# Logits, weight splits, queries and the last sums put in other places in a mix-and-experts block

## The edit

The logits are computed with the tokens in rows: eight small matmuls of 16 columns per batch write straight to the layout that the routing reads, without the copies out (ScalarE) and the second small matmuls; VectorE adds two halves instead, and the scale of the logits is applied only to the second largest. Matmuls that only kept TensorE busy are gone. The subtractions that give the low part of the input weights move from VectorE to GpSimd, which normalises 7 tiles instead of 10 (ScalarE 9 instead of 6). VectorE normalises batches 5 and 7 instead of 3, 5 and 7. The slots are computed from PSUM without a copy, and the first scatters wait for the first choice of slots only. ScalarE makes the norms of batch 0 before it copies queries out. The queries of batches 6 and 7 are projected after the first two jobs of the loop, not between the projections. At the end the sums run one piece ahead instead of three, and the last two tiles are pieces of their own.

```diff
-POOL_TILES = 10
-
-DVE_BATCHES = (3, 5, 7)
+POOL_TILES = 7
+
+DVE_BATCHES = (5, 7)
+
+LATE_GROUP = B // 2 - 1
...
+PIECES = [slice(t, t + 2) for t in range(0, NT - 2, 2)] + [slice(t, t + 1) for t in (NT - 2, NT - 1)]
...
+        def query_bank(g, m):
+
+            return bank[1 + 2 * m] if g == LATE_GROUP else bank[4 + m]
...
+            for k in range(KD):
+                pool.wait_ge(s_wh, k + 1)
+                pool.tensor_tensor(win_l[:, k, :], winf[:, k, :], win_h[:, k, :].bitcast(F32),
+                                   ALU.subtract).then_inc(s_wl, 1)
...
+            pool.wait_ge(s_slots, 1)
             for t in range(NT):
                 scatter(0, t)
+            pool.wait_ge(s_slots, 2)
...
-            normalise(4); normalise(5)
+            for t in range(4, 8):
+                normalise(t)
             turned_high(2)
             normalise(8); normalise(9)
             turned_high(3)
-            logits_out(0)
+            normalise(12); normalise(13)
             turned_high(4)
-            normalise(12); normalise(13)
             high_weights(0)
             turned_high(5)
             high_weights(1)
-            logits_out(1)
             turned_high(6)
             turned_high(7)
...
-            act.activation(rt[:, 7, :], rt[:, 2, :], ACT.Exp).then_inc(s_ex, 1)
+            act.activation(rt[:, 7, :], rt[:, 6, :], ACT.Exp).then_inc(s_ex, 1)
             act.activation(unused[:, 2:3], ones[:, 0:1], ACT.Sqrt)
+            copy_right(0)
             high_part(0, 0)
-            copy_right(0)
-            queries_out(0, 0)
             norms(0)
-            queries_out(0, 1)
             high_part(0, 1)
-            queries_out(1, 0)
-            queries_out(1, 1)
-            queries_out(2, 0)
-            queries_out(2, 1)
+            for g in range(2):
+                queries_out(g, 0)
+                queries_out(g, 1)
...
                 if b == 1:
+                    queries_out(2, 0)
+                    queries_out(2, 1)
                     high_part(0, 2)
                     high_part(0, 3)
-                    queries_out(3, 0)
                 if b == 2:
-                    queries_out(3, 1)
                     high_part(0, 4)
                     high_part(0, 5)
...
+                if j == 2:
+                    queries_out(LATE_GROUP, 0)
                 hidden(j, u)
+                if j == 2:
+                    queries_out(LATE_GROUP, 1)
                 if u == 0:
...
-            def logits(q):
-
-                if q == 0:
+            def logits(b):
+
+                if b == 0:
                     pe.wait_ge(s_wgl, 1)
-                first, many = LOGITS[q][0], len(LOGITS[q])
-                pe.wait_ge(s_hTl, first + many)
-                if logit_bank(q) is bank[6]:
-                    past(pe, s_lT, q)
-
-                o = logit_bank(q)[:, 0:many * S]
-                tokens = [[a[:, first:first + many, :, k, :] for k in range(KD)] for a in (hT_h, hT_l)]
-                pe.matmul(o[0:2 * E, :], wg[:, 0, :], tokens[0][0], start=True, stop=False)
-                for k in range(KD):
-                    pe.matmul(o[0:E, :], wg_h[:, k, :], tokens[1][k], start=False, stop=False)
-                pe.matmul(o[0:2 * E, :], wg[:, 1, :], tokens[0][1], start=False, stop=True).then_inc(s_logit, 1)
-
-            def logit_rows(q):
-                pe.wait_ge(s_lT, q + 1)
-
-                for t in range(TPB * LOGITS[q][0], TPB * (LOGITS[q][-1] + 1)):
-                    ins = pe.matmul(bank[7][:, t * E:(t + 1) * E], lT[:, t * P:(t + 1) * P],
-                                    cst[0:2 * E, C_BOTH:C_BOTH + E], start=True, stop=True)
-                ins.then_inc(s_rows, 1)
+                pe.wait_ge(s_hTh, b + 1)
+                pe.wait_ge(s_hTl, b + 1)
+                for u in range(TPB):
+                    t = TPB * b + u
+                    for i, a in enumerate((hT_h, hT_l)):
+                        for k in range(KD):
+                            ins = pe.matmul(bank[7][:, 2 * E * t:2 * E * (t + 1)], a[:, b, u, k, :], wg[:, k, :],
+                                            start=(i + k == 0), stop=(i + k == KD))
+                ins.then_inc(s_logit, 1)
...
-            turn_h(2)
-            logits(0)
-            turn_h(3)
+                turn_h(part + 1)
+                logits(part - 1)
+
...
-            turn_h(4)
-            keep_warm(bank[5][:, 0:P], 4)
-            logits(1)
-            turn_h(5)
-            logit_rows(0)
-            turn_h(6)
-            turn_h(7)
-            logits(2)
-            logit_rows(1)
-            logits(3)
-            pe.wait_ge(s_wf, 1)
-            keep_warm(bank[4][:, 0:P], 2)
-            logits(4)
-            logit_rows(2)
-            logit_rows(3)
-            logit_rows(4)
+            for b in range(2, B - 2):
+                turn_h(b + 2)
+                logits(b)
+            logits(B - 2)
+            logits(B - 1)
             pe.wait_ge(s_wl, KD)
...
+                    if late:
+
+                        pe.wait_ge(s_qc, KD * (LATE_GROUP + 1))
...
-            queries(3, 0)
-
-            pe.wait_ge(s_ranks, 1)
+
+            pe.wait_ge(s_slots, 1)
             mix(0)
             project(3)
-            queries(3, 1)
             mix(1)
...
-            with pe.Fori(0, (JOBS - 3) // 2) as i:
+            def two_blocks(i, late=False):
                 this, nxt = from_carried()
                 for u in range(2):
-                    this, nxt = nxt, job_step(2 * i + u, u, this, nxt, turned=i + 1)
+                    this, nxt = nxt, job_step(2 * i + u, u, this, nxt, turned=i + 1, late=late and u == 0)
                 for r, v in zip(carried, (this, nxt)):
                     pe.reg_mov(r, v)
+
+            two_blocks(0)
+
+            wait(pe, s_sil, 2)
+            wait(pe, s_hid, 2)
+            queries(LATE_GROUP, 0)
+            queries(LATE_GROUP, 1)
+            two_blocks(1, late=True)
+            with pe.Fori(2, (JOBS - 3) // 2) as i:
+                two_blocks(i)
...
-            def low_weights(k):
-                dve.wait_ge(s_wh, k + 1)
-                dve.tensor_tensor(win_l[:, k, :], winf[:, k, :], win_h[:, k, :].bitcast(F32),
-                                  ALU.subtract).then_inc(s_wl, 1)
...
             moments(3)
-            normalise(3)
             moments(4)
             turned_low(2)
+            turned_low(3)
             whole_weights()
-            turned_low(3)
             normalise(5)
             turned_low(4)
             normalise(7)
-            low_weights(0)
-            turned_low(5)
-            low_weights(1)
-            turned_low(6)
-            turned_low(7)
+            for b in range(5, B):
+                turned_low(b)
...
-                dve.wait_ge(s_rows, len(LOGITS))
-                dve.wait_ge(s_dev, 1)
-                link(dve.tensor_tensor(et(lgs[:, :]), bank[7][:, 0:ET].rearrange("p (t e) -> p e t", e=E),
-                                       bc(dev2[:, :], NT), ALU.mult))
+                dve.wait_ge(s_logit, B)
+                both_parts = bank[7][:, 0:2 * ET].rearrange("p (t n e) -> p n e t", n=2, e=E)
+                link(dve.tensor_copy(et(tmp[:, :]), both_parts[:, 1, :, :]))
+                link(dve.tensor_tensor(et(lgs[:, :]), both_parts[:, 0, :, :], et(tmp[:, :]), ALU.add))
...
+                dve.tensor_reduce(m2, te(slot[:, :]), AX_X, ALU.max).then_inc(s_below, 1)
+                dve.wait_ge(s_below, 1)
+
+                dve.wait_ge(s_dev, 1)
+                dve.tensor_tensor(rt[:, 6, :], m2, dev2[:, :], ALU.mult).then_inc(s_second, 1)
...
-            def ranks_out():
+            def slots():
+
                 dve.wait_ge(s_pos, 1)
-                dve.tensor_copy(ranks[:, :], bank[7][:, 0:ET + E]).then_inc(s_ranks, 1)
-
-            def slots():
-
-                dve.wait_ge(s_ranks, 1)
-                count = ranks[:, ET:ET + E]
+                count = bank[7][:, ET:ET + E]
                 link(dve.tensor_tensor(et(tmp[:, :]), count.rearrange("p (e a) -> p e a", a=1).broadcast_to([P, E, NT]),
                                        et(cst[:, C_GRID:C_GRID + ET]), ALU.is_gt))
                 link(dve.tensor_reduce(nblk[:, :], et(tmp[:, :]), AX_X, ALU.add))
                 link(dve.tensor_tensor_scan(blk_end[:, :], ones[:, 0:E], nblk[:, :], 0.0, ALU.mult, ALU.add))
                 link(dve.tensor_tensor(blk_beg[:, :], blk_end[:, :], nblk[:, :], ALU.subtract))
-                link(dve.tensor_scalar(blk_beg[:, :], blk_beg[:, :], float(P), None, ALU.mult))
-                link(dve.tensor_tensor(et(slot[:, :]), et(ranks[:, 0:ET]),
-                                       blk_beg[:, :].rearrange("p (e a) -> p e a", a=1).broadcast_to([P, E, NT]), ALU.add))
+                link(dve.scalar_tensor_tensor(
+                    et(slot[:, :]), blk_beg[:, :].rearrange("p (e a) -> p e a", a=1).broadcast_to([P, E, NT]), float(P),
+                    et(bank[7][:, 0:ET]), ALU.mult, ALU.add))
```

(108 more changed lines are left out.)

1 line of the change is left out of this document (removed).

## The computation

```python
xn = layernorm(x)                                  # x: 8 x 256 x 256
h = layernorm(xn, ln_w, ln_b)
Q, K, V = split(h @ W_in + b_in)
Q, K = rope_half(Q), rope_half(K)
A = sum(K / norm(K) * V, axis=-2)                  # one row per batch
s = (A[:, None, :] * Q) @ W_out + b_out + xn
logits = xn @ gate_weight.T                        # 2048 x 8
top_v, top_i = top_k(softmax(logits), 2); top_v /= top_v.sum(-1)
y = sum_e w[e] * ((silu(xn @ gate[e].T) * (xn @ up[e].T)) @ down[e].T)
out = x + s * silu(y)
```

## The kernel as it stood

| what | value |
|---|---|
| median time of three runs | 289.75 us (289.11 to 291.24) |
| profiled execution: its own time / its span | 289.25 us / 287.4 us |
| TensorE matmul busy | 273.0 us (95%) |
| VectorE / ScalarE / GpSimd busy | 163.5 / 134.3 / 195.3 us |
| TensorE busy in 0 to 30 us, mean granted clock | 25.66 us, 0.89 |
| TensorE busy in 30 to 68.3 us, granted clock | 37.67 us, 1.00 |
| TensorE busy in 68.3 to 88.2 us, granted clock | 17.01 us, 0.91 |
| TensorE busy in 88.2 to 258 us, granted clock | 169.80 us, 1.00 |
| TensorE busy in 258 to 287.4 us, granted clock | 22.81 us, 0.97 |
| one scatter (L478) on GpSimd, and the gap before the next | 0.96 to 1.0 us, 0.30 us |
| one projection group of 6 matmuls of 512 columns (L896) | 1.4 us from start to start |
| rank matmuls (L950), start, after project(0) and project(1) from 30.02 us | 35.74 us |
| VectorE subtraction of a 128x768 weight half (L1124) | 0.95 us |
| GpSimd subtraction, 128x2048 (L522) | mean 4.62 us |
| VectorE at the end: sum of 2 tiles (L1373), multiplication (L1386), addition (L1388) | 0.68 or 0.69 us each |
| ScalarE at the end: SiLU of 2 tiles (L791) | 0.63 us |

### Profiler output for the unedited kernel

One profiled execution on the slowest core, in us unless ns is written; L12 is line 12 of the kernel. 1 busy time (PEld: TensorE's weight loads), 2 busy tenths in 40 slices (PEclk: granted clock), 3 DMA queues, 4 the chain that ended last, 5 costly groups with the idle time before them and its releaser, 6 DMA issues.

```text
span 287.4 us, 6367 instructions
## 1 busy us (share of the span) xinstructions
PE 273.0 (95%) x1704; PEld 240.1 (84%) x1705; DVE 163.5 (57%) x405; ACT 134.3 (47%) x299; POOL 195.3 (68%) x175
## 2 busy tenths in 40 slices
PE   7789999998898999999999999999999999999991
PEld 7457989987796898989898888888888989898990
DVE  3696794997374766666666343343334333434876
ACT  3556956657734645464545343434343434332320
POOL 3879937777788698099699099359329507777750
PEclk9689999999899999999999999999999999999998
DMA  6999999367326437216417316645821124545564
GB/s 202 388 362 350 356 385 343 111 236 247 133 85 216 154 73 247 69 57 203 129 57 238 95 56 213 192 131 168 267 98 57 40 61 144 165 117 140 166 184 146
DMA packets 33922, 50.88 MB, mean 177 GB/s; under 512 B 3057, under 2 KB 29425, under 8 KB 32882
## 3 DMA queue, kind: packets, MB, share of 16 engines
q1 hardware_dynamic: 28816, 32.52, 34.5%
q0 software_dynamic: 4800, 18.09, 20.4%
q10 hardware_dynamic: 290, 0.08, 0.1%
HBM read 28.48 MB, written 22.21 MB: 176 GB/s over the span
## 4 chain that ended last, share of the span: by engine, by line
PE 72%; POOL 11%; DVE 6%; issue 5%; DMA 3%; ACT 1%; SPq 0%; POOLq 0%; DVEq 0%; ACTq 0%
PE bank L969 35%; PE bank L991 18%; POOL rows L478 10%; PE bank L978 5%; PE bank L931 3%; PE bank L942 3%; DMA rows<-xn,slots_i 2%; PE bank L864 2%; PE bank L934 2%; PE bank L842 1%; PE bank L818 1%; DMA xs<-in_x 1%; DVE st_gu L1386 1%; ACT work_j L586 1%; DMA xg<-rows 1%
## 5 line engine op out<-in xcount | busy, mean ns | idle before, releaser
L969 PE MATMUL bank<-gu_h,parts_j 128*128 x312 | 102.4, 409 | 0.0
L969 PEld LDWEIGHTS bank<-gu_h,parts_j 128*128 128x128 f32 x312 | 56.4, 191 | 10.8 <-issue 0.2
L969 PE MATMUL bank<-gu_l,parts_j 128*128 x156 | 62.1, 398 | 0.0
L1315 DVE TENSOR_TENSOR parts_j<-bank,parts_j 128x512 fp32r<-128x512 f32 x39 | 27.0, 692 | 56.3 <-ACT parts_j L732 56.3
L991 PE MATMUL bank<-dn_h,parts_j 128*128 x312 | 56.6, 279 | 0.3 <-DVE parts_j L1315 0.3
L991 PEld LDWEIGHTS bank<-dn_h,parts_j 128*128 128x128 f32 x312 | 50.2, 188 | 4.0 <-issue 0.5
L737 ACT ACTIVATE work_j<-bank 128x256 f32<-128x256 f32 x39 | 15.0, 384 | 78.4 <-PE bank L991 78.4
L1309 DVE SCALAR_TENSOR_TENSOR work_j<-bank,wrow,work_j 128x512 f32<-128x512 f32 x39 | 29.3, 751 | 38.5 <-PE bank L969 38.5
L504 POOL TENSOR_TENSOR gu_h<-st_gu,ones 128x2048 fp32r<-128x2048 f32 x6 | 21.6, 3599 | 36.0 <-PE bank L991 36.0
L991 PE MATMUL bank<-dn_l,parts_j 128*128 x156 | 43.7, 280 | 0.0
L478 POOL DMA_INDIRECT rows<-xn,slots_i x32 | 31.3, 980 | 13.5 <-issue 12.5
(11 more groups left out here) (172 smaller groups left out, 476.0 us busy)
## 6 DMA issues: line engine op xcount, KB each, us to landing
st_gu<-in_w_gu POOLq DMA_DIRECT2D x6, 1024.0 KB, 5.3
rows<-parts_j SPq DMA_DIRECT2D x1, 5304.0 KB, 27.2
xg<-rows SPq DMA_DIRECT2D x39, 136.0 KB, 2.2
given<-parts_j SPq DMA_DIRECT2D x1, 4992.0 KB, 22.5
given<-work_j SPq DMA_DIRECT2D x39, 128.0 KB, 1.8
work_j<-in_w_dn POOLq DMA_DIRECT2D x6, 512.0 KB, 4.3
st_gu<-in_w_gu SPq DMA_DIRECT2D x2, 1024.0 KB, 9.3
work_a<-in_x SPq DMA_DIRECT2D x4, 512.0 KB, 4.2
```

What stands on the lines that cost most here:

```text
L969: ins = pe.matmul(bank[2 * up + u][:, :], a[:, u, k, :], c, start=(n == 0), stop=(n == 3 * KD - 1))
L1315: dve.tensor_tensor(dT_l[:, u, :, :], bank[4][:, :], dT_h[:, u, :, :].bitcast(F32), ALU.subtract).then_inc(s_dT, 1)
```

## On the chip

Slower: a run takes 1.8% more time than it did.

The changed kernel took 295.55 us (median of four runs, 295.31 to 295.76) against 290.31 us for the kernel before on the same chip (289.11 to 291.24). The ratio is 1.0183, 95% interval [1.0139, 1.0226]: 1.8% slower.

What follows compares the result with a forecast made beforehand. Outside the TensorE-bound job loop, GpSimd's 32 scatters and the arithmetic behind the last gathers were taken to set the time. From 289.75 us, 3.0 in front and 2.2 at the end came off: 284.5 us, range 281.8 to 287.4.

Steps and rivals of the forecast that it cites:

- The front: Before the job loop: first scatter about 38.5 us instead of 41.53, 3.0 us earlier, which moves the loop.
- two projected batches: Ahead of the rank matmuls: the batches take 5.7 us, so the rank matmuls come near 33.4 us instead of 35.7.
- The order of dependences: In front: logits, GpSimd's weight subtractions, projection, rank matmuls, slots, then scatters, all needed by job 4's rows.
- the slots: Behind the rank matmuls: lose a copy and two small operations, about 0.7 us, and come near 37 us.
- 32 scatters at 1.26 us each: GpSimd in the kernel before: scatters begin at 41.53 us and end near 84 us; job 4's rows need all.
- a projection start of 27.5 us: In front: projection starts when GpSimd's weight subtractions end, near 27.5 us, 2.3 us earlier.
- The way to the other side: Clock halves as projection starts: 5.7 us becomes about 11, time near 291 us; slower by over 1% had 0.03.
- The queries moved behind job 1: In the job loop: two query groups, 2.8 us, fall into TensorE's wait for the scatters; neither save nor cost.
- The end: VectorE's tail behind the last gathers: about two and a half operations of 0.69 us and half a SiLU leave, 2.2 us.
- The sum: Whole kernel: 289.75 - 3.0 - 2.2 = 284.5 us.

## Review

### Why the prediction was wrong

**The main cause.** The change let TensorE's clock fall to half in the front of the kernel, and that delayed the scatters, which all later work waits for. It took six filling matmuls out of TensorE's stream, made its logits of 16-column matmuls, and put VectorE's work for batch 5 behind four weight products. TensorE stood 2.19 us and then had only transposes and 16-column matmuls; its granted clock was 0.50 from 21.7 to 38.7 us where the kernel before had 1.00. With nine filling matmuls put into that one wait, and nothing else changed, the kernel ran in 0.9948 [0.9901, 0.9995] of the time before, instead of 1.0183 [1.0139, 1.0226]. By the medians of all executions (290.23 us against 290.01 for the kernel before) the loss is made good and no more, and single executions lay between 287.52 and 296.12 us: in one traced execution with these nine matmuls in place (and six more at job 4) the clock fell again at 29.7 us and the first scatter came at 45.53 us.

**The front, forecast 3.0 us earlier, came 4.3 us later.** This is the step that failed: it timed the new logits and the two projected batches at full clock. The forecast had the logits end near 26.5 us, the rank matmuls near 33.4 and the first scatter near 38.5. They came at 32.9, 41.28 and 45.81 us. Eight logit matmuls took 1.85 us instead of 1.04 and two projected batches 8.4 us instead of 5.7. The order of dependences was read rightly: in the kernel with the nine filling matmuls GpSimd began to scatter at 40.44 us, 1.1 us ahead of the kernel before, although its two projections still lost 1.6 us to a later fall of the clock. Without that loss it would have been near 38.8 us, by my estimate from these rows, close to the forecast. Two smaller errors partly cancel in this: the logits ended at 28.5 us there, not at 26.5, and the slots took 3.5 us behind the rank matmuls where the kernel before took 4.6, which saves 1.2 us and not 0.7. Two figures of the forecast are loose: 32 scatters at 1.26 us each end near 82 us, not 84 (the kernel before ended them at 83.7, with a pause between its halves), and a projection start of 27.5 us is 2.5 us earlier than 30.02, not 2.3.

**The way to the other side was named, and priced too low.** The forecast put a fall of the clock as the projections start at 291 us. That is only 0.4% above the kernel before, within the band of 1% that had a chance of 0.14; slower by over 1%, which is what came, had 0.03. What came was that mechanism earlier and longer: it began 11 us ahead of the projections. The light logits themselves ran at half speed, and two further losses came with it that the forecast did not have, at job 4 and in every job (both below). The rows alone gave reason for a larger chance: the kernel before already showed 0.91 as mean clock between 68.3 and 88.2 us, beside waits, and the diff took out instructions that compute nothing, so that their only use could be the clock.

**Idle time or light work.** The runs point to both, and neither has a fixed effect here. With VectorE's work reordered so that TensorE had no wait at all between 10.5 and 24 us, the clock still fell at 23.3 us among the 16-column logits, and the first scatter came at 44.99 us. The time was 1.0030 [0.9987, 1.0074] of before all the same, and in the trace half of the 3.2 us gained on the changed kernel came because the clock happened to hold at job 4. With the later filling matmuls out of the kernel before, a wait of 1.79 us did not lower the clock, but it fell later, behind sixteen small matmuls, and the time rose by 0.8% [0.3%, 1.2%]. With twenty filling matmuls, nine in the wait and eleven among the late logits, the clock was 1.00 from 20 to 96 us, but the first scatter came at 45.59 us. How much of the fall is due to the wait and how much to the narrow matmuls, no run separates. The Trainium skill, in "TensorE: Matmul & The Clock Gate", section "What's actually happening", says that the throttled state is the default and that activity releases it. The traces agree as far as they go: apart from stretches that hold a change the granted clock reads 0.50 or 1.00, and in the kernel before the first 24 records of filling took 4.95 us (0.21 us each), where eight at 19.19 us took 1.06 (0.13 each), although the granted clock reads 1.00 at both. They add that a TensorE shown as busy in every stretch can still drop to the lower level.

**The queries moved behind job 1** were forecast to fall into the wait for the scatters, at no cost. Their 2.8 us did: TensorE still waited 1.75 us behind them for the rows of job 4 (1.23 us before). But the clock fell 1 us behind that wait, at 93.4 us, and the next twelve gate and up matmuls took 4.44 us instead of 2.89. That is 1.55 us that the sum did not have. The kernel before had such a fall too (0.50 from 70.7 to 74 us), but ahead of its wait for the scatters, which took it up. It is not certain to happen: behind waits of 1.70 and 2.39 us in two other runs the clock stayed at 1.00, behind 1.67, 1.89 and 2.85 us it fell. Six filling matmuls in the wait held it, yet the time with them (0.9964 [0.9925, 1.0002]) can't be told from the time without.

**Every job became slower by 0.047 us.** No term stood for it. The change drops a tensor and eight columns of constants, so tensors declared behind it start 576 bytes earlier (544 of the tensor, 32 of the constants), the stationary operands of the projections and of the down matmuls among them, and the matmuls of 256 columns take 1.44 us for twelve instead of 1.41. With both put back, unused, in the kernel with the nine filling matmuls, a job took 4.86 us instead of 4.90, with the same instructions. Which operand's start matters is not shown. Over the 32 jobs between two rows of the trace this is 1.5 us.

**The end, forecast 2.2 us shorter, was 1.2 us shorter in all.** The terms named in the forecast, two and a half operations of 0.69 us and half a SiLU of 0.63, add up to 2.0 us, and that is what the last stretch gave: from the start of the last gather to the end of VectorE it took 6.22 us instead of 8.20. Of this 2.0 us, 0.8 was lost again further ahead, as the second half of the gathers had to wait for the last store, which took 3.48 us to land.

**The sum** as the rows have it, from the turn of job 4 on: 4.61 later at that turn, 1.66 over that job, 1.49 in the 32 jobs behind it, 1.20 given back at the end: 6.56 us, as VectorE's last instruction shows (291.44 against 284.88). The last store landed 0.4 us sooner behind it, so that the span grew by 6.2 us; the medians lie 5.2 us apart. What the change would bring with the clock held and the addresses kept stays open: no run had both the clock at 1.00 in front and an early first scatter.

### What to carry to other kernels

When a change takes work off TensorE, or makes its matmuls narrow, look at the granted clock of the stretch before pricing anything in it: busy time does not show whether the clock will hold. Instructions whose results nobody reads can be there for a reason, and belong on the side of costs when they go. Matmul times in a loop can shift with the start of a buffer, so keep the layout fixed when comparing two orders of work, or compare the duration of one and the same group of matmuls first.

### What the runs showed of the hardware that was not expected

- The granted clock fell to 0.50 at 23.3 us with TensorE busy without a break since 10.5 us, among transposes and matmuls of 16 columns. Back at 1.00 it was only at 36.9 us there, and at 38.7 us in the changed kernel, 5.9 us into the wide projections that started at 32.85 us.
- The same kernel took different times as the clock happened to fall: two executions with nine filling matmuls took 287.52 us at a mean granted clock of 0.988 and 291.39 us at 0.975. The mean clock is not all of it, as a third took 289.08 us at 0.976.
- Around 10 us the clock was low in every trace, but for 3 to 10 us, differently from execution to execution. In the three traces where this lasted to 19.5 us or later the first scatter came at 45.0 to 45.6 us.
- Twelve fp32r matmuls of 256 columns took 1.44 us or 1.41 us at full clock, with the operands' start moved by 576 bytes and nothing else changed. Groups of twelve with 512 columns moved less (2.80 and 2.82 us against 2.79).
- Waits of TensorE of 1.79 and 2.39 us left the clock at full, one of 1.67 us was followed by a fall.
